# VectorE's order of work in a fused attention and expert kernel: both row maxima first, the routing's last part later, a plan in five pieces

**Profiler page.** One profiled execution on the slowest core, in us unless ns is written; L12 is line 12 of the kernel. 1 busy time (PEld: TensorE's weight loads), 2 busy tenths in 40 slices (PEclk: granted clock), 3 DMA queues, 4 the chain that ended last, 5 costly groups with the idle time before them and its releaser, 6 DMA issues.

```text
span 361.6 us, 10965 instructions
## 1 busy us (share of the span) xinstructions
PE 307.1 (85%) x3633; PEld 275.5 (76%) x3633; DVE 223.8 (62%) x941; ACT 185.0 (51%) x448; POOL 199.8 (55%) x259
## 2 busy tenths in 40 slices
PE   2799999979969969798486999799899999999930
PEld 2677877857857758586364898799899999999930
DVE  3557676786795867958936869633684333334653
ACT  3277766755746736555367353554644444444400
POOL 3432333221746756645525378677777876556670
PEclk9999999998989989989987699899999999999995
DMA  7435513120131211570134122221145442319255
GB/s 225 130 103 166 189 31 89 29 79 16 54 97 45 69 31 52 144 203 22 41 74 108 30 69 73 74 71 52 49 101 119 126 117 64 83 41 357 81 149 174
DMA packets 41237, 34.61 MB, mean 96 GB/s; under 512 B 5044, under 2 KB 36950, under 8 KB 41184
## 3 DMA queue, kind: packets, MB, share of 16 engines
q1 hardware_dynamic: 33152, 23.62, 23.8%
q0 software_dynamic: 4320, 8.47, 7.0%
q10 hardware_dynamic: 3712, 1.84, 1.8%
HBM read 22.35 MB, written 12.01 MB: 95 GB/s over the span
## 4 chain that ended last, share of the span: by engine, by line
PE 77%; issue 9%; DVE 7%; POOL 2%; DMA 2%; ACT 1%; POOLq 0%; SPq 0%; DVEq 0%; ACTq 0%
PE ps_sc L1529 17%; PE ps_proj L1542 9%; PE ps_o L1542 8%; PE ps_proj L1413 4%; PE ps_o L1491 4%; PE ps_proj L1416 4%; PE ps_sc L1377 4%; PE ps_sc L1389 3%; PE ps_sc L1372 3%; PE ps_o L1425 2%; PE ps_xT L1433 2%; PE ps_tail L1466 2%; PE ps_proj L1438 2%; PE ps_proj L1439 2%; PE ps_xT L1407 2%
## 5 line engine op out<-in xcount | busy, mean ns | idle before, releaser
L648 POOL DMA_INDIRECT picked<-yo,xg x71 | 72.1, 1016 | 16.3 <-issue 11.5
L1529 PE MATMUL ps_sc<-xt,w1c 128*128 128x128 f32 x568 | 78.7, 284 | 1.8 <-DVE w1c L1288 1.0
L1529 PEld LDWEIGHTS ps_sc<-xt,w1c 128*128 128x128 f32 x568 | 72.4, 200 | 2.6 <-issue 1.9
L630 POOL DMA_INDIRECT rows<-xr,posi x64 | 63.2, 988 | 18.1 <-issue 17.5
L783 ACT ACTIVATE probT<-ps_sc 128x512 f32<-128x512 f32 x71 | 42.4, 597 | 45.8 <-PE ps_sc L1529 44.9
L581 POOL TENSOR_TENSOR kblk<-kT,headcol 128x256 f32<-128x256 f32 x32 | 19.6, 612 | 78.0 <-ACT kT L716 76.3
L1162 DVE TENSOR_REDUCE rowmax<-ps_sc 128x4 f32<-128x512 f32 x64 | 44.0, 687 | 26.8 <-PE ps_sc L1393 26.1
L684 ACT ACTIVATE probT<-ps_sc,pencol 128x512 f32<-128x512 f32 x64 | 44.0, 687 | 26.8 <-PE ps_sc L1393 23.1
L1542 PE MATMUL ps_proj<-w2s,probT 128*128 x288 | 39.8, 283 | 0.0
L1542 PE MATMUL ps_o<-w2s,probT 128*128 x280 | 37.1, 275 | 0.0
L1542 PEld LDWEIGHTS ps_proj<-w2s,probT 128*128 128x128 f32 x288 | 36.8, 200 | 0.0
(11 more groups left out here) (163 smaller groups left out, 637.3 us busy)
## 6 DMA issues: line engine op xcount, KB each, us to landing
xg<-rows SPq DMA_DIRECT2D x71, 65.0 KB, 1.9
ctxs<-ctxT SPq DMA_DIRECT2D x32, 128.0 KB, 2.2
xs<-x SPq DMA_DIRECT2D x8, 256.0 KB, 3.3
maskbc<-mask SPq DMA_DIRECT2D x8, 256.0 KB, 4.1
w1s<-w SPq DMA_DIRECT2D x4, 512.0 KB, 4.0
w2s<-w SPq DMA_DIRECT2D x8, 256.0 KB, 4.4
maskbc<-picked SPq DMA_DIRECT2D x4, 512.0 KB, 6.0
out<-xs ACTq DMA_DIRECT2D x6, 256.0 KB, 2.3
```

The lines of the kernel that those rows point to most:

```text
L630: nc.gpsimd.indirect_dma_start(out=rows, out_offset=bass.IndirectOffsetOnAxis(ap=posi[:, i, pick, b:b + 1], axis=0), in_=xr[:, i, pick, b, ...
L648: nc.gpsimd.indirect_dma_start(out=picked, out_offset=bass.IndirectOffsetOnAxis(ap=xg[:, r, D + 1:D + 2].bitcast(I32), axis=0), in_=yo[:, ...
L1529: last = nc.tensor.matmul(ps_score[j % DEEP][:, c * 128:(c + 1) * 128], w1c[:, j % DEEP, c * 128:(c + 1) * 128], xt[:, j % XRING, :], star ...
```

**Old kernel.**

- median of 3 runs: 363.1 us (361.74 to 363.13)
- profiled execution: 363.47 us, span 361.6 us
- busy, share of the span: PE 85%, DVE 62%, POOL 55%, ACT 51%
- mean granted TensorE clock: 0.944
- row maxima, one half (L1162): 687 ns each, x64
- 60 to 100 us, PE busy: 18.36 and 18.47 of each 20.00 us
- 165 to 180 us, busy: PE 8.75, DVE 13.62 of 15.00 us
- 280 to 320 us, PE busy: 40.00 of 40.00 us

**Computes.**

```
# x [32,128,128], ctx [32,128,256], mask [32,128]; 8 heads of 16; 8 experts, hidden size 512
k, v = split((ctx @ W_src.T + b_src) * mask)
q = (layernorm(x) @ W_tgt.T + b_tgt) * mask
scores = where(mask == 0, -inf, q @ k.T / sqrt(16))
x = x + tanh(g_xattn) * (concat([layernorm(x), softmax(scores) @ v]) @ W_out.T + b_out)
z = layernorm(x)
probs = softmax(z @ router_w.T)
topv, topi = top_k(probs, 2); topv /= topv.sum(-1) + 1e-9
y = sum over the two picks of topv * (gelu(z @ w1[topi]) @ w2[topi])
out = x + tanh(g_ffn) * y
```

**Change tried.** VectorE takes the far maximum of a sequence at the top of the next step, right before the near one. The routing's second part moves behind the query (`qT`) and residual (`xs`) operations of its step; its third part moves from there to the next step, behind both maxima, except for the groups that are routed among the expert slots. `tw` becomes a tensor_tensor with a broadcast operand. The first plan is cut in five pieces at steps (8,0) to (9,0) instead of three at (8,1) to (8,3).

```diff
-                    then(nc.vector.tensor_scalar(tw[:, :], tinv[:, :], tgates[:, 1:2], None, ALU.mult))
+                    then(nc.vector.tensor_tensor(tw[:, :], tinv[:, :], tgates[:, 1:2].broadcast_to([128, GROUP]),
+                                                 ALU.mult))
...
                 def count_full():
                     slots_of_total(1, 1, ALU.is_ge)
+
+                def end_full():
                     then(nc.vector.tensor_tensor(
                         upto[:, :, :], below,
                         bounds[:, eight(1)].unsqueeze(1).broadcast_to([128, EXPERTS, EXPERTS]), ALU.mult))
                     then(nc.vector.tensor_reduce(ends[:, eight(0)], upto[:, :, :], AX.X, ALU.add))
+                    hop(0)
 
                 def pass_ends():
-                    hop(0)
                     slots_past(first, last, 0, 1)
 
+                def sum_up():
+                    sums(first, last, 1, sexp, sgone)
+
                 def write():
-                    sums(first, last, 1, sexp, sgone)
                     written(first, last, iota128[:, first:last])
                     assert planned[0] == PLANNED[0]
 
-                return count_full, pass_ends, write
+                return count_full, end_full, pass_ends, sum_up, write
...
                 n = sequence(g, k, LAG_SCORE + 1)
                 if n is not None:
+                    dve.wait_ge(s_sc, n + 1)
+                    if n == 0:
+                        dve.wait_ge(s_zero, 3)
+                    highest(n, FAR, s_max_far)
                     wait(dve, s_exp_near, n)
                     highest(n, NEAR, s_max)
...
                     place_picks(G)
+                G = group(g - 1, LAG_ROUTE)
+                if k == 0 and G is not None and not in_slots(G):
+                    parts[3]()
...
                 if k == 3 and group(g, LAG_ROUTE) is not None:
                     parts[1]()
-                    parts[2]()
...
-                n = sequence(g, k, LAG_SCORE)
-                if n is not None:
-                    dve.wait_ge(s_sc, n + 1)
-                    if n == 0:
-                        dve.wait_ge(s_zero, 3)
-                    highest(n, FAR, s_max_far)
-                if k == 3 and group(g, LAG_ROUTE) is not None:
-                    parts[3]()
+                G = group(g, LAG_ROUTE)
+                if k == 3 and G is not None:
+                    parts[2]()
+                    if in_slots(G):
+                        parts[3]()
...
+                piece = {(8, 0): 0, (8, 1): 1, (8, 2): 2, (8, 3): 3, (9, 0): 4}.get((g, k))
+                if piece is not None:
+                    first_pieces[piece]()
...
-                piece = {(8, 1): 0, (8, 2): 1, (8, 3): 2}.get((g, k))
-                if piece is not None:
-                    first_pieces[piece]()
```

**Estimate beforehand.** From 20 to 185 us TensorE sets the pace, VectorE at group ends. Savings of 7.7 us, most of 1.52 and 1.03 us, and 1.8 us sum to 12 us, perhaps 2 more from clock; expected 353 us, 347 to 361 us.

**Outcome.** The kernel now needs 3.3% less time.

| | before | after |
|---|---|---|
| median | 362.6 us (361.74 to 363.13, 4 runs) | 350.9 us (349.35 to 351.52, 4 runs) |
| span of the profiled execution | 361.6 us | 348.9 us |
| mean granted TensorE clock of it | 0.944 | 0.961 |

The ratio of after to before is 0.967, with a 95% interval of 0.963 to 0.971: 11.7 us faster. An execution over 1.5% slower than the fastest of the same kernel is left out of a ratio, but not of a median.

A forecast was written before the change was run, and what follows sets the result against it.

The forecast's parts named there:

- the clock: TensorE between about 20 and 185 us: shorter gaps leave it at its full clock, perhaps 2 us more.
- a term of 7.7 us: Group ends: routing's third part behind the near maximum saves 0.4 us, three times 2.1, and 1.0 with half the plan's writing.
- the two steps with the plan: Plan pieces and residual add leave the space between the maxima and fill VectorE's wait, freeing most of 1.52 and 1.03 us.
- six steps with statistics: Statistics no longer stand between the two maxima: some 0.3 us in each of about six steps, 1.8 us.
- this case: `x2n` inherits the stall: three large group-end savings vanish, 5 to 6 us remain, near 358 us; four chances in ten.
- The way to end slower: `x2n` takes the whole stall, both maxima and ScalarE's far exponent late; three ends lose over 1 us each net: 366 us.

**Why the prediction was right, and where its terms were off.**

The time measured is 350.9 us; 353 us was predicted with a range of 347 to 361 us. The gain measured is 11.7 us. The prediction's sum was 12 us, and perhaps 2 us more from the clock, and its forecast stood 2 to 4 us above that sum. The mechanism behind about a third of the 12 us was right; the rest was a term of 7.7 us of which 3 us came, and that the total still fits is luck: other terms were larger than thought.

**The main cause.** Both row maxima now stand at the top of a step, so that the work which stood between them fills VectorE's wait for the next scores. That move alone took 362.7 us to 355.8 us, and undoing it alone in the changed kernel gave 358.2 us. It is about 7 of the 11.7 us, clock included. The prediction had this mechanism: it put 2.5 us on the two steps with the plan and 1.8 us on six steps with statistics. The plan's two steps went from 12.53 to 9.89 us, by 2.6 us, and most of it does not need the plan's five pieces: with the plan back in three pieces they took 10.41 us. The statistics were mis-sized. At full clock the step directly behind an end went from 5.27 to 4.81 us and the one after it from 5.10 to 4.81 us, 0.75 us for the two, where the prediction had 0.3 us for a step. With four such pairs, and 1.1 us from three earlier steps of that kind, that is an estimated 4.1 us in place of 1.8 us. The waits of 0.28 us from which the prediction took its 0.3 us are only the part that TensorE spent idle ahead of one transpose.

**The term that failed.** The prediction said that moving the routing's third part behind the maxima, and at the fifth end half of the plan's writing, saves 0.4 us at the first of five group ends, 2.1 us at each of the next three, since `tw` stalled there for 1.86 us, and 1.0 us at the fifth: 7.7 us. The waits for the row maxima do not follow it. They were 1.14, 2.77, 2.73, 2.64 and 3.42 us and are 1.17, 2.74, 2.69, 2.65 and 2.36 us: only the fifth fell. The stall went to the next operation in line: the fourth `x2n` takes 2.05 us. The end steps as a whole became 0.53, 0.45, 0.51, 0.43 and 1.06 us shorter, 3.0 us in all; the fifth is as predicted. What the first four gained lies ahead of the wait for the maxima: with the routing's second part behind the residual add, TensorE waits for that add 0.71 us in place of 1.26 us at the first end, and at the next three not at all in place of some 0.2 us, with 0.24 us less of busy time. With the third part alone put back, the waits at the five ends grew by 1.9 us and the kernel took 354.2 us (ratio to before 0.974, 0.969 to 0.980, where the full change has 0.967, 0.963 to 0.971): the part's own 0.2 to 0.5 us at each end, and nothing of the 1.7 us by which `tw` had stalled. The prediction had this case with four chances in ten, at 358 us; the case came true and the time did not, because the statistics and the clock gave more than thought.

**A cost it left out.** At the end that has the first `x2n` but no routing, TensorE's wait for the maxima grew from 0.52 to 1.12 us: both maxima stand behind the `x2n` now. The same 1.12 us are there with both maxima moved alone.

**The clock.** The prediction gave TensorE's clock perhaps 2 us, by shorter gaps. In the profiled pair, the steps behind the first, second and fifth end became 2.06, 1.94 and 1.59 us shorter; 0.46 us of each of the first two is what the order gives at full clock. In the step at 81.73 us, four transposes took 1.06 us before and 0.60 us after, with waits of 1.14 and 1.17 us ahead; the granted clock of 80 to 100 us went from 0.91 to 1.00. So here it was not a shorter gap. In half-microsecond windows from 79 to 91 us of before the granted clock is 1.00 or 0.50, the levels 2.4 and 1.2 GHz, with a value between only where it changes: it fell right behind a stretch of some 1.1 us without a matmul, and rose again while TensorE worked. Which steps are hit changes with small shifts: with `tw` alone changed in the kernel before, the step behind the first end took 5.3 us instead of 6.9 us and the one behind the second 7.9 us instead of 6.8 us. How much of the gain this was can only be estimated. The lead gained from 25 to 186 us is 12.4 us; the order gives 3.0 us at the ends, 4.1 us with the statistics and 2.6 us with the plan, less 0.6 us at the first `x2n`, which is 9.1 us, and 3.3 us are left. That is the clock, less 1.1 us that the changed kernel loses in one step in which ScalarE waits 2.05 us for an indirect DMA. In the medians the clock's share is smaller, since the profile of the kernel before had a lower mean clock (0.944) than most of its executions. In the 45 that were taken beside the experiments (median clock 0.952) the time falls by 2.0 us for each 0.01 of mean granted clock, by a straight line through them. This puts the kernel before at 361.0 us at 0.961, the clock of the changed kernel's profile, 10 us above 350.9 us, and leaves less than 2 us for the clock. No experiment held the order fixed and changed the clock, so this share is an estimate and not shown by a run of its own.

**What the stall is.** It is GpSimd's bias add, `xs` plus a broadcast row, 1.27 us. With the bias add moved ahead of GpSimd's indirect DMAs in the changed kernel, `x2n` took 1.12 us beside two indirect DMAs, `topp`, an operation of the routing with two inputs in SBUF, took 1.24 us beside the bias add, and the time was 348.1 us. The form of the VectorE operation did not help: `tw` stalled 1.86 us as a tensor_scalar and as a tensor_tensor, and `x2n` had one operation of 2.05 us as a tensor_scalar and one of 2.11 us as a scalar_tensor_tensor. So the new form of `tw` does nothing against the stall: undone in the changed kernel, it gave 351.7 us, no difference that was measured. Put alone into the kernel before, it gave 360.9 us, a ratio of 0.994 (0.990 to 0.997), for which no cause was found. The Trainium skill, "SBUF — State Buffer", section "SBUF: two separate sides", says that a VectorE operation in a two-port mode, or one with two SBUF inputs beside a GpSimd operation that reads SBUF, shares a port pair with GpSimd: whichever starts first holds it for its whole instruction, and the other waits in full. The traces agree for the bias add and `topp`, which is recorded 0.05 us behind the bias add and took 1.24 us beside its 1.27 us. By the recorded starts they do not agree on who comes first in the other case: the fourth `x2n` started at 98.2 us, 0.7 us ahead of the bias add's recorded start at 98.88 us, and still ended only after it. No run shows when the pair was really taken.

**The risk that did not come.** The way to end slower was that both maxima behind a stalled `x2n` make ScalarE's far exponent late. The exponent is late, ScalarE waits 3.1 us for the far maximum at the second end, but TensorE's wait there did not grow. Only at the first `x2n` did it, by the 0.6 us above.

**What was left on the table.** With `x2n` moved to ScalarE the changed kernel took 342.3 us (0.946, 0.941 to 0.951), faster than both kernels. The bias add then stalls `tw`, which no longer stands ahead of the maxima, and TensorE's wait at the second end falls from 2.74 to 0.22 us. With the old order the same step gave a ratio of 0.963 (0.955 to 0.971), with executions from 348.3 to 356.0 us; there `tw` stalls 1.87 us ahead of the near maximum, and the waits with the statistics and the plan stay. So moving `x2n` alone, a change at the operation that stalls, did about as much by the ratio as the whole reordering (0.967); the medians are 353.6 and 350.9 us.

**What to carry to other kernels.**

- An operation that stalls on another engine passes the stall on when it is moved: find what it waits for, and ask which operation will stand beside that afterwards. Here, removing the operation behind which TensorE waits (8.6 us) was worth more than moving one part around the stall (3 us).
- In an in-order engine, put the results that others wait for at the first point at which their input can be there, and let all else run into the wait for that input; this order alone was worth 7 of 363 us.
- The wait that a profile prints ahead of one instruction is not what a step loses. Compare the lengths of whole steps at the same clock: here 0.28 us of printed wait stood for 0.75 us in a group.
- Two steps of a pipeline with nearly the same waits can differ by over 1.5 us through TensorE's clock; compare the length of one fixed group of matmuls before putting a gain down to the order.

**What was not expected of the hardware.**

- A tensor_tensor on 128x4 numbers stalled beside GpSimd's bias add as long as a tensor_scalar: 1.86 us for what takes 0.16 us alone.
- GpSimd's indirect DMAs stalled neither `x2n` nor `sel`; behind an indirect DMA the bias add kept VectorE out from 0.55 to 0.7 us ahead of its own recorded start. Whether it is the end of the indirect DMA or the add waiting in line that holds VectorE was not tried.
